# Order of the weight splits, padding from two queues, and who adds epsilon in a gated attention and experts kernel

**Profiler page.** How to read it: one execution, slowest core, us unless ns; L and a number is a source line. 1 busy time by engine, 2 the same in 40 slices (tenths; PEclk the granted TensorE clock), 3 DMA queues, 4 the chain that set the end, 5 groups by cost and what they waited for, 6 DMA issues and landing times. The chain is left out here.

```text
span 1526.4 us, 26253 instructions
## 1 busy us (share of the span) xinstructions
PE 1418.1 (93%) x7489; PEld 1046.6 (69%) x7490; DVE 1062.3 (70%) x2166; ACT 775.5 (51%) x1711; POOL 670.2 (44%) x1062
## 2 busy tenths in 40 slices
PE   7999987999999999999999998749999985999698
PEld 6888764777777777777777775538788773676365
DVE  5586645666676666676666776468887782899798
ACT  3321114555565555555555555445555542777654
POOL 0022232443435543435533443526666664454586
PEclk9999987999999999999999999869999997999799
DMA  6899861121112121021221023377887785764055
GB/s 207 240 284 303 267 187 48 42 75 55 38 66 74 69 75 47 35 74 68 75 75 47 34 75 111 138 223 218 235 232 236 226 237 207 211 200 119 32 204 207
DMA packets 105780, 213.41 MB, mean 140 GB/s; under 512 B 9776, under 2 KB 24112, under 8 KB 105712
## 3 DMA queue, kind: packets, MB, share of 16 engines
q1 hardware_dynamic: 94912, 176.96, 37.7%
q0 software_dynamic: 10800, 35.60, 6.0%
HBM read 132.34 MB, written 80.19 MB: 139 GB/s over the span
## 5 line engine op out<-in xcount | busy, mean ns | idle before, releaser
L958 ACT ACTIVATE attend_weights<-attend_score,attend_shift 120x512 f32<-120x512 f32 x256 | 172.5, 691 | 68.8 <-DVE attend_shift L1089 68.8
L1327 POOL TENSOR_SCALAR attend_minus_mean<-attend_row_sum 128x1 f32<-128x1 f32 x64 | 16.1, 252 | 342.1 <-DVE attend_x L1174 341.9
L1089 DVE TENSOR_REDUCE attend_shift<-attend_score 120x4 f32<-120x2048 f32 x64 | 146.1, 2282 | 3.0 <-PE attend_score L834 3.0
L1061 DVE TENSOR_TENSOR attend_x_t_lo<-attend_turns,attend_x_t_hi 128x512 fp32r<-128x512 f32 x128 | 86.8, 688 | 74.7 <-ACT attend_x_t_hi L940 74.7
L940 ACT ACTIVATE attend_x_t_hi<-attend_turns 128x512 fp32r<-128x512 f32 x128 | 74.7, 599 | 100.3 <-PE attend_turns L797 100.2
L135 PE MATMUL experts_sums<-expert_w,experts_x_t_lo 128*128 x284 | 119.7, 421 | 1.3 <-DVE experts_x_t_lo L1483 1.3
L137 PE MATMUL experts_sums<-expert_w,experts_x_t_hi 128*128 x284 | 113.0, 398 | 0.0
L136 PE MATMUL experts_sums<-expert_w,experts_x_t_hi 128*128 x284 | 112.9, 398 | 0.0
L135 PE MATMUL attend_sums<-wo_hi,attend_out_t_lo 128*128 128x512 f32 x256 | 104.0, 406 | 6.0 <-DVE attend_out_t_lo L1082 6.0
L135 PE MATMUL attend_sums<-attend_x_t_hi,wq_lo 128*128 128x512 f32 x256 | 106.6, 416 | 1.4 <-DVE attend_x_t_lo L1061 1.4
L135 PE MATMUL attend_sums<-wg_hi,attend_x_t_lo 128*128 128x512 f32 x256 | 106.2, 415 | 0.9 <-DVE attend_x_t_lo L1061 0.9
(11 more groups left out here) (280 smaller groups left out, 3937.9 us busy)
## 6 DMA issues: line engine op xcount, KB each, us to landing
experts_x<-routed SPq DMA_DIRECT2D x71, 258.0 KB, 3.6
experts_bias<-in_L_ffn_be SPq DMA_DIRECT2D x71, 256.0 KB, 4.2
attend_x<-in_x SPq DMA_DIRECT2D x16, 1024.0 KB, 5.6
out_x<-x SPq DMA_DIRECT2D x32, 512.0 KB, 2.8
x<-results SPq DMA_DIRECT2D x15, 1028.0 KB, 8.0
raw<-in_x SPq DMA_DIRECT2D x8, 1024.0 KB, 8.7
prepare_raw<-in_x SPq DMA_DIRECT2D x8, 1024.0 KB, 8.6
expert_raw<-in_L_ffn_We SPq DMA_DIRECT2D x8, 1024.0 KB, 7.5
```

Source lines behind the costliest of these rows:

```text
L958: act.activation(weights[0:KEYS, m % 2, g, :], score[0:KEYS, g, :], ACT.Exp, bias=shift[0:KEYS, m % 2, g:g + 1], accum_out=total[0:KEYS, m ...
L1061: dve.tensor_tensor(lo, turns[:, bank], hi.bitcast(F32), ALU.subtract).then_inc(S["turn_done"], 1)
L1089: dve.tensor_reduce(shift[0:KEYS, m % 2, :], score[0:KEYS], AX_X, ALU.max, negate=True).then_inc(S["shifted"], 1)
L1327: pool.tensor_scalar(minus_mean1[:, i:i + 1], row_sum1[:, i:i + 1], -1.0 / D, None, ALU.mult).then_inc(S["mean1_made"], 1)
```

**Starting point.**

| | before |
|---|---|
| median of 3 runs | 1527.32 us |
| profiled execution, its own time | 1528.21 us |
| span of its profile | 1526.4 us |
| PE busy (matmul) | 1418.1 us, 93% |
| DVE busy | 1062.3 us, 70% |
| ACT busy | 775.5 us, 51% |
| POOL busy | 670.2 us, 44% |
| granted TensorE clock, mean | 0.964 |

**Computes.**

```python
x = x + tanh(g_xattn[0]) * L0_xattn(layernorm(x), ctx, ...)     # 16 heads, 120 keys
x = x + tanh(g_ffn[0]) * L0_ffn(layernorm(x), Wg, bg, We, be)   # 8 experts
x = x + tanh(g_xattn[1]) * L1_xattn(layernorm(x), ctx, ctx, ...)
x = x + tanh(g_ffn[1]) * L1_ffn(layernorm(x), ...)              # ternary weights

def L0_ffn(x, Wg, bg, We, be):
    probs = softmax(x @ Wg + bg)         # over 512 columns
    idx = argmax(probs)
    e = idx % 8
    return relu(x @ We[e] + be[e]) * probs[idx]

def layernorm(x, eps=1e-05):
    return (x - mean(x)) / sqrt(var(x) + eps)
```

**Patch.** Four parts. (a) The eight paddings are issued by two queues, SyncE's and ScalarE's, four each. (b) In the last two iterations the high and low parts of experts are made at other places: high part 0 before the square of row tile 1, high parts 4 and 5 of the order inside the last iteration, a low part between two gate steps, and the residual sums of row tiles 2 and 3 each before a low part; the index search of row tile 2 stands before the gate sum of row tile 3. (c) Where nothing is fetched, GpSimd takes the mean of a row tile and normalises it before it takes the next mean. (d) In the experts VectorE instead of GpSimd adds epsilon to the variance, after the mix of the next tile, and `moments` and `spread` have two places.

```diff
+        def write_pads(eng, which):
+            eng.wait_ge(S["pads_placed"], 1)
+            for e in which:
+                at = eng.value_load(experts["pad_at"][0:1, e:e + 1], min_val=0, max_val=EXPERTS * REGION - P)
+                eng.dma_start(t["routed"][bass.ds(at, P), :], experts["pads"][:]).then_inc(S["pads_written"], 16)
...
                     load_expert(2)
-                    sp.wait_ge(S["pads_placed"], 1)
-                    for e in range(EXPERTS):
-                        at = sp.value_load(experts["pad_at"][0:1, e:e + 1], min_val=0, max_val=EXPERTS * REGION - P)
-                        sp.dma_start(t["routed"][bass.ds(at, P), :], experts["pads"][:]).then_inc(S["pads_written"], 16)
+                    write_pads(sp, range(EXPERTS // 2))
...
                     routed_hi(r, 3)
+                if not attend:
+                    expert_hi(HI[4])
...
                     gate_mass(p, 1)
+                if not attend:
+                    expert_hi(HI[5])
...
                     square_of(b, odd, 0)
+                if attend and not prefetch:
+                    expert_hi(HI[0])
+                if attend:
                     square_of(b, odd, 1)
                 if attend and not prefetch:
-                    expert_hi(HI[0])
                     expert_hi(HI[1])
...
             iterations(act, iteration)
-            for e in HI[4:]:
-                expert_hi(e)
+            expert_hi(HI[6])
+            write_pads(act, range(EXPERTS // 2, EXPERTS))
+            expert_hi(HI[7])
...
                     gate_best(p, 1, logits_at[1])
+                if not attend:
+                    expert_lo(DVE_LO[2])
+                if route:
                     logits_at[2] = gate_logits(s, p, 2)
...
+                if route and not attend:
+                    gate_best(p, 2, logits_at[2])
                 if route:
                     logits_at[3] = gate_logits(s, p, 3)
+                if route and attend:
                     gate_best(p, 2, logits_at[2])
+                if route:
                     gate_best(p, 3, logits_at[3])
...
+                if attend:
+                    add_up(s, b, odd, 2)
                 if attend and not prefetch:
                     expert_lo(DVE_LO[0])
                 if attend:
-                    add_up(s, b, odd, 2)
+                    add_up(s, b, odd, 3)
                 if attend and not prefetch:
                     expert_lo(DVE_LO[1])
-                if attend:
-                    add_up(s, b, odd, 3)
...
             plan()
-            for e in DVE_LO[TILES - 2:]:
+            for e in DVE_LO[3:]:
                 expert_lo(e)
...
-                if attend:
+                if attend and prefetch:
                     mean_routed(s, b, 0)
...
+                elif attend:
+                    for i in range(TILES):
+                        mean_routed(s, b, i)
+                        normalize_routed(b, odd, i)
...
-        stats, moments = mem.sbuf("stats", [P, 6]), mem.sbuf("moments", [P, 2])
-        spread = mem.sbuf("spread", [P, 1])
+        stats, moments = mem.sbuf("stats", [P, 6]), mem.sbuf("moments", [P, 2, 2])
+        spread = mem.sbuf("spread", [P, 2])
...
-                wait_apart(pool, measured, n + 1, passed)
-                pool.tensor_scalar(spread[:], moments[:, 1:2], EPS, None, ALU.add).then_inc(spread_made, 1)
                 pool.wait_ge(spread_made, n + 1)
-                pool.tensor_tensor(x[k][:, D:D + 1], spread[:], experts["minus_half"][:, 0:1], ALU.pow).then_inc(istd_made, 1)
+                pool.tensor_tensor(x[k][:, D:D + 1], spread[:, k % 2:k % 2 + 1], experts["minus_half"][:, 0:1], ALU.pow
+                                   ).then_inc(istd_made, 1)
...
-                wait_apart(dve, offset_made, n, passed)
-                dve.bn_aggr(moments[:], stats[:]).then_inc(measured, 1)
+                if not (isinstance(n, int) and n < 2):
+                    wait_apart(dve, offset_made, n - 1, passed)
+                dve.bn_aggr(moments[:, k % 2, :], stats[:]).then_inc(measured, 1)
+
+            def spread_of(n, k):
+
+                wait_apart(dve, measured, n + 1, passed)
+                dve.tensor_scalar(spread[:, k % 2:k % 2 + 1], moments[:, k % 2, 1:2], EPS, None, ALU.add).then_inc(spread_made, 1)
...
                 dve.scalar_tensor_tensor(x[k][:, 0:D], inner[k % 2][:], x[k][:, D + 2:D + 3], x[k][:, 0:D],
                                          ALU.mult, ALU.add).then_inc(mixed, 1)
+                if not (isinstance(n, int) and n == 0):
+                    spread_of(n - 1, (k - 1) % BUFFERS)
...
             measure(SLOTS - 1, (SLOTS - 1) % BUFFERS)
+            spread_of(SLOTS - 1, (SLOTS - 1) % BUFFERS)
```

More of the change, by code:

```diff
@@ L1431, in tile @@
                 n = i * BUFFERS + k
-                wait_apart(pool, measured, n + 1, passed)
-                pool.tensor_scalar(spread[:], moments[:, 1:2], EPS, None, ALU.add).then_inc(spread_made, 1)
                 pool.wait_ge(spread_made, n + 1)
-                pool.tensor_tensor(x[k][:, D:D + 1], spread[:], experts["minus_half"][:, 0:1], ALU.pow).then_inc(istd_made, 1)
+                pool.tensor_tensor(x[k][:, D:D + 1], spread[:, k % 2:k % 2 + 1], experts["minus_half"][:, 0:1], ALU.pow
+                                   ).then_inc(istd_made, 1)
                 wait_apart(pool, istd_made, n + 1, passed)
-                pool.tensor_scalar(x[k][:, D + 1:D + 2], moments[:, 0:1], x[k][:, D:D + 1], -1.0, ALU.mult, ALU.mult
+                pool.tensor_scalar(x[k][:, D + 1:D + 2], moments[:, k % 2, 0:1], x[k][:, D:D + 1], -1.0, ALU.mult, ALU.mult
                                    ).then_inc(offset_made, 1)
```

**After the run.** New time over old: 0.995, so faster.

The kernel after the change takes 1517.88 us (median of 11 runs, 1516.22 to 1521.8), the kernel before beside it 1526.62 us (11 runs, 1522.99 to 1529.14). The ratio is 0.995, 95% interval 0.9939 to 0.9961, that is 6.0 to 9.3 us faster. The profiled execution took 1520.71 us, its span is 1518.6 us, its mean granted TensorE clock 0.966.

A forecast was written before the change was run, and what follows sets the result against it. The prediction took TensorE to be fed late at the attention's end and behind the experts, and full in between. It summed 6 + 3 + 1.5, less about 1, to 9.5 us and predicted 1518 us, between 1512.5 and 1524.5.

The forecast's parts named there:

- 1.5 us in the expert loop: Expert loop: some of TensorE's waits for rows that were reloaded late go, about 1 to 2 us, summed as 1.5.
- less 1: Whole kernel: about 1 us taken off the summed gains for waits that reappear.
- In the experts TensorE needs 3.23 us a tile, GpSimd 3.20 us.: Expert loop: TensorE needs about 3.23 us a tile; GpSimd falls from 3.20 to 2.9 us and catches up.
- The last three tiles should come about 3 us earlier.: End of the experts: the last three tiles, issued 3.2 us each after TensorE's end, come about 3 us earlier.
- The gate should start some 3 us earlier.: End of first attention: residual first and each row tile normalised at once start the gate some 3 us earlier.
- The first expert rows load about 6 us earlier.: End of first attention: reordering, two queues and moved splits together, overlap counted once, load these rows about 6 us earlier.
- two splits moved off the end of VectorE's queue: End of first attention: two splits moved into waits leave 6.7 us of VectorE's remaining 8.89 us of splits.
- Two queues halve the first.: End of first attention: two queues halve the 9.83 us in which one queue issues the eight paddings.
- The way to the other side, VectorE as the loop's limit,: Expert loop: VectorE 0.2 us a tile over TensorE's need loses 14 us, kernel about 1532 us; chance of slower 0.05.
- The 0.37 us of slack: Expert loop: VectorE's 0.15 to 0.2 us of added work a tile just fits 0.37 us idle ahead of the bias sum.

**Why the prediction's time was right and its account was not.**

The forecast was 1518 us, the measured median is 1517.88 us. It was a sum of 6 us at the attention's end, 3 us behind the last expert product and 1.5 us in the expert loop, less 1. The sum came out, but of its three terms one had the wrong sign, one was nearly four times too small and one was half as large again as measured. That they added up to the measured time was luck.

**The main cause** is the operation taken from GpSimd in the expert loop. With the new expert loop alone the kernel took 1516.01 us against 1524.76 us before (ratio 0.9952, 0.9937 to 0.9967); with the changed attention's end alone it took 1524.95 us (0.9997, 0.9982 to 1.0012). With the changed attention's end and epsilon on VectorE, but one place for the moments, it took 1517.81 us against 1524.11 us (0.9959, 0.9947 to 0.9971), so moving epsilon is the cause and the second place is not.

- **"In the experts TensorE needs 3.23 us a tile, GpSimd 3.20 us."** This step failed, and with it the 1.5 us for the loop; the traces show 5.5 us (239.6 to 234.1 us from the first to the last product). The 3.20 us came from the last tiles, which stand behind the loop. There the gap ahead of the offset operation is about 0.10 us. In the loop that handles eight tiles a turn it is 0.21 us and GpSimd needs 3.31 to 3.39 us a tile (median 3.35 us), so GpSimd set the pace and not TensorE: in the middle of the loop VectorE waited 0.68 us a tile (median) for GpSimd's offset and in the median not at all for TensorE's product. With its operation gone GpSimd's own work is 2.90 us a tile, as forecast, and the distance is 3.23 us, 0.12 us less for each of the 56 tiles at that pace, or 6.7 us (an estimate), of which 5.5 us were left: one gap of 5.0 us before and 5.7 us after between two issues, and some of 0.2 to 1 us more than usual, stand in the loops. TensorE's busy share could not show this: it is 40.00 of 40.00 us from 1125 to 1165 us before and after, but with 194 and 199 matmuls. The Trainium skill, "Perfetto Trace Analysis", section "Identifying the Most-Contended Engine", calls the busy share of matmuls no good measure of headroom, since they are pipelined; this trace agrees.
- **"The last three tiles should come about 3 us earlier."** Right in kind, too large in size; 1.9 us were measured from the last product to the next attention's first turn (17.0 to 15.1 us), and one trace with the old loop shows 15.6 us, so it may be as little as 0.5 us.
- **"The gate should start some 3 us earlier."** Right: gate sum 0 came 2.9 us earlier, counted from the last batch's first residual sum, and 1.8 to 2.6 us in four other kernels with the same reordering.
- **"The first expert rows load about 6 us earlier."** This step failed, and with it the 6 us: they load 2.0 us later, counted from the first residual sum of the attention (739.3 and 741.3 us). The forecast priced the split moved into a wait at its usual 2.3 us and overlooked that GpSimd's two splits run in the same stretch. A row that it cited showed such a collision: GpSimd's operation on 128x1, 0.21 to 0.23 us elsewhere, took 2.20 us at 970.28 us, beside a split that VectorE had begun at 970.11 us. It also counted two splits moved off the end of VectorE's queue where the change moves one (8.89 us of four splits became 6.68 us of three). Beside GpSimd's splits the moved one took 9.13 us and held gate sum 2 back by 5.2 us. With this split put back at the end the stretch took 737.5 us and the kernel 1513.06 us (ratio 0.994, 0.9919 to 0.9962, which overlaps the change's interval); with this split alone moved, on the kernel before, it took 1527.29 us against 1524.11 us (1.0027, 1.0011 to 1.0044). The Trainium skill, "SBUF — State Buffer", section "Who interferes with whom", says that a VectorE instruction with two SBUF inputs contends with a GpSimd instruction that reads SBUF, that the ports which they share are an exclusive lock, and that the order of issue decides who blocks. The trace agrees that the later one stands still. Read as the order in which operations start, that rule would have given VectorE's split, begun at 979.72 us, its turn when GpSimd's first split ended at 982.2 us; measured, it stood still for the 6.97 us that both of GpSimd's splits still had, and ended 2.16 us behind the second.
- **"Two queues halve the first."** (The first is the time in which the eight paddings are issued.) The issue time did halve, 9.83 to 4.65 us, but the time from the first padding to the load of rows fell only from 12.8 to 11.6 us. With two queues the DMA engines carried 371 to 374 GB/s at a share of 1.02, and the last padding needed 5.8 us to land, where it had needed 2.3 us. (It had landed at 1008.32 us; the forecast's 1009.3 us is the time at which the rows load.) It was then no longer the last to land: the last rows scattered by GpSimd came 0.74 us behind it, behind an indirect DMA that took 3.04 us beside a split of VectorE and takes 0.96 us in the median. The second queue was not timed alone. In the five traces with two queues 11.0 to 11.6 us pass from the first padding to the load of rows, in the three with one 12.8 to 13.1 us.
- **The way to the other side, VectorE as the loop's limit,** did not come: between 1125 and 1165 us VectorE still sits idle 0.05 to 0.24 us a tile (median 0.19) ahead of the bias sum, waiting for TensorE. The 0.37 us of slack that the forecast set against the added operation came from the last tiles, too; in the middle of the old loop its median at that place was 0.00 us, and the slack was the 0.68 us of waiting for GpSimd.

That the wrong terms cancelled (about 8 us too much at the attention's end, 4 us too little in the loop, 1 us too much behind it) leaves 5.4 us by the trace, with the 1 us that the forecast had taken off for new waits; the measured 6.0 to 9.3 us holds in addition what unchanged stretches vary between executions, which one trace of each kernel cannot separate.

**What to carry to other kernels.**

Read the limit of a loop from the distance between equal instructions of each engine in the middle of the loop, not at its ends and not from busy shares: the engine whose own operations and gaps add up to the distance is the limit. Here 0.3 us a tile taken from it was worth more than all the reordering of the attention's end. Before work is moved into an engine's idle time, look at what the other engines do in that stretch: a split that VectorE does in 2.3 us can take 9 us there. A wait between two engines may be doing useful work as a spacer; take it away only with the operation that makes it needed.

**What the runs showed of the hardware.**

- VectorE's split of 128x2048 with both inputs in SBUF, started beside two GpSimd operations of 4.6 us in a row, did not get its turn between them; it ended 2.16 or 2.17 us behind the second in all five kernels that have it there (7.65 to 9.49 us, where it takes 2.3 us alone). VectorE's operations with an input from PSUM ran beside the same GpSimd operations in their usual 0.68 to 0.69 us.
- The collision goes both ways. GpSimd's indirect DMA that scatters rows, 0.96 us in the median, took 3.04 or 3.05 us in every one of the eight traces where it started beside VectorE's split of 128x2048 behind the last batch. With two places for the moments and epsilon on GpSimd, GpSimd's power of 0.57 us took 1.14 us when it started with VectorE's mix of 0.72 us, and that kernel took 1531.52 us (1.0054 of before, 1.0037 to 1.007).
- In the expert loop an indirect DMA costs GpSimd 1.06 to 1.13 us and about 0.80 us ahead of it in which no row of GpSimd stands: 1.9 us of its 3.35 us a tile.
- Two queues issuing paddings of 258 KB each, beside GpSimd's scatter, brought the DMA engines to 374 GB/s; one queue reached 329 GB/s at most in the same stretch. With transfers of 1 MB SyncE's queue alone moved 374 GB/s (975 to 979 us, before).
